# Layer 0's head joined to its attention phase, and the last attention computed with merged weights

**Profile.** One profiled execution on the slowest core, in us unless ns is written; L12 is line 12 of the kernel. 1 busy time (PEld: TensorE's weight loads), 2 busy tenths in 40 slices (PEclk: granted clock), 3 DMA queues, 4 the chain that ended last, 5 costly groups with the idle time before them and its releaser, 6 DMA issues. The chain is left out here.

```text
span 1740.7 us, 26473 instructions; the slowest of 8 cores (1726.3 to 1740.7 us)
## 1 busy us (share of the span) xinstructions
PE 1402.0 (81%) x9486; PEld 943.8 (54%) x9486; DVE 1279.8 (74%) x2332; ACT 925.0 (53%) x1485; POOL 383.0 (22%) x429
## 2 busy tenths in 40 slices
PE   0598997899899689969968299985865899667698
PEld 0477886455443244458855178872333687436455
DVE  7477888699799979967778378886956855385553
ACT  0477785677477768877716244434543332165121
POOL 4254553000000000023240168771003001002000
PEclk9999999899999899989989699997977897598699
DMA  8221221343345455688958377756000000000000
GB/s 247 70 74 62 75 85 49 121 170 121 133 157 182 167 176 180 200 283 295 303 177 266 116 195 201 193 146 198 35 1 25 14 14 1 0 1 25 1 1 24
DMA packets 106945, 208.26 MB, mean 120 GB/s; under 512 B 14016, under 2 KB 51904, under 8 KB 105792
## 3 DMA queue, kind: packets, MB, share of 16 engines
q1 hardware_dynamic: 106816, 206.58, 37.4%
HBM read 133.07 MB, written 73.40 MB: 119 GB/s over the span
## 5 line engine op out<-in xcount | busy, mean ns | idle before, releaser
L1018 PE MATMUL q4c_ps_u<-X,wuT_high 128*128 128x512 f16 x384 | 115.4, 382 | 18.1 <-PEq L72 18.1
L1018 PE MATMUL q4b_ps_u<-X,wuT_high 128*128 128x512 f16 x384 | 115.5, 383 | 8.4 <-PEq L72 4.7
L1018 PE MATMUL q4a_ps_g<-X,wgT_high 128*128 128x512 f16 x384 | 115.6, 383 | 1.2 <-ACT X L1112 1.2
L2288 DVE TENSOR_REDUCE hmax<-q8a_ps_h 128x2 f32<-128x1024 f32 x64 | 75.2, 1219 | 5.5 <-PE q8a_ps_h L2202 5.2
L1561 PE MATMUL q4d_ps_d<-wdT_high,uq 128*128 128x256 f16 x384 | 66.3, 278 | 16.0 <-DVE uq L1506 16.0
L2012 ACT ACTIVATE mlstm_E<-mlstm_ps_a 128x512 f32<-128x512 f32 x96 | 57.2, 596 | 37.1 <-PE mlstm_ps_a L1950 21.4
L1018 PE MATMUL q4a_ps_g<-X,wgT_low 128*128 128x512 f16 x192 | 73.4, 382 | 0.0
L1018 PE MATMUL q4c_ps_u<-X,wuT_low 128*128 128x512 f16 x192 | 73.3, 382 | 0.0
L1018 PE MATMUL q4b_ps_u<-X,wuT_low 128*128 128x512 f16 x192 | 73.3, 382 | 0.0
L2079 DVE TENSOR_TENSOR mlstm_C<-mlstm_ps_qk,mlstm_E 128x512 f32<-128x512 f32 x96 | 65.4, 682 | 10.1 <-PE mlstm_ps_qk L1971 8.5
L1018 PEld LDWEIGHTS q4c_ps_u<-X,wuT_high 128*128 128x128 f16 x384 | 37.7, 98 | 64.4 <-issue 19.7
(11 more groups left out here) (630 smaller groups left out, 4320.8 us busy)
## 6 DMA issues: line engine op xcount, KB each, us to landing
units<-q4a_gate SPq DMA_DIRECT2D x24, 512.0 KB, 2.6
q4b_gate<-units SPq DMA_DIRECT2D x24, 512.0 KB, 4.3
units<-q4b_gate SPq DMA_DIRECT2D x24, 512.0 KB, 4.9
q4c_prod<-units SPq DMA_DIRECT2D x24, 512.0 KB, 4.4
units<-q4c_prod SPq DMA_DIRECT2D x24, 512.0 KB, 5.2
q4d_o<-units SPq DMA_DIRECT2D x24, 512.0 KB, 7.3
values<-q4d_vp SPq DMA_DIRECT2D x32, 260.0 KB, 4.7
mlstm_va<-values SPq DMA_DIRECT2D x32, 260.0 KB, 3.6
```

The costliest lines, as they stand in the source:

```text
L1018: mm = nc.tensor.matmul(out[:, b * TB:(b + 1) * TB], weights[:, h * H0 + j * P:h * H0 + (j + 1) * P], xp[:, (part * DH + h) * TB:(part * D ...
L2288: v.tensor_reduce(k.hmax[:, :].rearrange("p (f n) -> p f n", f=FC)[:, j:j + PAIR, c], ps_h[:, at:at + PAIR * TB].rearrange("p (f t) -> p f ...
```

**Old kernel.**

| what | value |
|---|---|
| time, median of 3 runs | 1751.62 us (1743.26 to 1753.25) |
| the profiled execution's own time | 1742.43 us |
| its span on the slowest core (all: 1726.3 to 1740.7) | 1740.7 us |
| TensorE matmul busy | 1402.0 us, 81% |
| VectorE busy | 1279.8 us, 74% |
| ScalarE busy | 925.0 us, 53% |
| GpSimd busy | 383.0 us, 22% |
| DMA | 208.26 MB, mean 120 GB/s |

**Reference program.**

```python
# residual step around every sub-layer: x = x + tanh(gate) * sublayer(layernorm(x)), 32 sequences of 256 x 256
def _L0_xattn_ref(event_f, img_f, Wq, bq, Wk, bk, Wv, bv):      # event_f = layernorm(x), img_f = context
    q = jnp.einsum('bnc,cd->bnd', event_f, Wq) + bq
    k = jnp.einsum('bnc,cd->bnd', img_f, Wk) + bk
    v = jnp.einsum('bnc,cd->bnd', img_f, Wv) + bv
    p_attn = jax.nn.softmax(jnp.einsum('bqc,bkc->bqk', q, k) * scale, axis=-1)
    return jnp.einsum('bqk,bkc->bqc', p_attn, v)

def lpbq_dequant(w):                                            # of the three weights of layer 0's feed-forward
    wb = w.reshape(O, I // BLOCK, BLOCK)                        # BLOCK = 32
    s = jnp.maximum(jnp.max(jnp.abs(wb), axis=-1, keepdims=True) / qmax, 1e-12)
    return (jnp.clip(jnp.round(wb / s), -qmax - 1.0, qmax) * s).reshape(O, I)

def _L3_xattn_ref(q, k, v, Wq, bq, Wk, bk, Wv, bv, Wo, bo):     # q = layernorm(x), k = v = context
    qp = jnp.einsum('bsd,ed->bse', q, Wq) + bq
    kp = jnp.einsum('bsd,ed->bse', k, Wk) + bk
    vp = jnp.einsum('bsd,ed->bse', v, Wv) + bv
    attn = jax.nn.softmax(jnp.einsum('bqd,bkd->bqk', qp, kp) * scale, axis=-1)
    out = jnp.einsum('bqk,bkd->bqd', attn, vp)
    return jnp.einsum('bsd,ed->bse', out, Wo) + bo
```

**Patch.**

- `phase_start` and the first `phase_ln` are gone. The attention phase of layer 0 loads its own weights first, then the context of sequence 0 and the first eighth of x, then the context of sequence 1 and the rest of x. It takes the statistics of x on VectorE (all of them ahead of the loop on that engine) and turns them into mean, reciprocal deviation and shift on GpSimd, in groups of 8 chunks.
- The three 4-bit weights are loaded in the loop; VectorE scales and rounds them in it, GpSimd divides and multiplies. They are turned in every second iteration from 8 on, no longer in 2 to 19.
- The last attention takes the form of layer 0's: query and key weights are multiplied into one matrix, value and output weights into another, ahead of the loop. The loop then has keys, values, scores and one output product, all in float16 parts. Its skewed loop is replaced by that of layer 0, unrolled.

```diff
-def phase_start(k, q4):
...
+    EVERY, SCALED, DIVIDED, ROUNDED, MULTIPLIED, TURNED = 8, 1, 4, 4, 7, 8
...
         def turning(n):
 
-            return divmod(n - 2, GROUPS) if 2 <= n < 2 + 3 * GROUPS else None
+            i, at = divmod(n - TURNED, EVERY)
+            return (i, at // 2) if 0 <= i < 3 and at % 2 == 0 else None
+
+        def due(n, first):
+
+            i, at = divmod(n - first, EVERY)
+            return i if 0 <= i < 3 and at == 0 else None
...
                 for b in range(NB):
                     wait(sp, ctx_split, b - 1)
                     sp.dma_start(ctxT[b % 2][:, :], k.ctxT[b]).then_inc(ctx_loaded[b % 2], 16)
+                    if b == 0:
+                        load_x(0)
+                    if b == 1:
+                        for g in range(1, k.NC // XG):
+                            load_x(g)
                     if b >= 2:
                         store(b - 2)
+                    if b in (2, 6, 10):
+                        sp.dma_start(w4[b // 4], q4[b // 4]).then_inc(w4_loaded[b // 4], 16)
...
+                def norms(g):
...
+                    pool.wait_ge(in_stat, (g + 1) * XG)
+                    pool.tensor_tensor(diff[:, :], st[:, :, 1], st[:, :, 4], ALU.subtract).then_inc(ln_step, 1)
+                    pool.tensor_tensor(mean, st[:, :, 1], st[:, :, 4], ALU.add).then_inc(ln_step, 1)
+                    pool.tensor_tensor(m2[:, :], st[:, :, 2], st[:, :, 5], ALU.add).then_inc(ln_step, 1)
...
+                    pool.wait_ge(ln_step, 11 * g + 9)
+                    pool.tensor_tensor(rstd, m2[:, :], c(-0.5), ALU.pow).then_inc(ln_step, 1)
+                    pool.wait_ge(ln_step, 11 * g + 10)
+                    pool.tensor_tensor(sh, mean, rstd, ALU.mult).then_inc(ln_step, 1)
+                    pool.wait_ge(ln_step, 11 * g + 11)
+                    pool.tensor_tensor(sh, c(1.0), sh, ALU.subtract).then_inc(ln_ready, 1)
...
                     if n == 0:
+                        norms(0)
                         pool.wait_ge(b_scaled, 2)
                     else:
                         add_bias(n - 1)
+                    if n == 1:
+                        for g in range(1, k.NC // XG):
+                            norms(g)
+                    if due(n, DIVIDED) is not None:
+                        w4_divide(due(n, DIVIDED))
+                    if due(n, MULTIPLIED) is not None:
+                        w4_multiply(due(n, MULTIPLIED))
...
+                x_low(0)
+                for n in range(XG // SC, NB):
+                    input_statistics(n)
                 for n in range(NB + 1):
...
+                    if on(n - 2):
+                        extremes(n - 2, k.xlow, ALU.min)
+                    if due(n, SCALED) is not None:
+                        w4_scales(due(n, SCALED))
+                    if due(n, ROUNDED) is not None:
+                        w4_round(due(n, ROUNDED))
...
+                pe.wait_ge(w_loaded, NW)
+                for m in range(DH):
+                    for h in range(DH):
+                        nc.tensor.matmul(ps_m[:, m * D:(m + 1) * D], WkT[:, h * D + m * P:h * D + (m + 1) * P], WqT[:, h * D:(h + 1) * D],
+                                         start=h == 0, stop=h == DH - 1)
...
+                for m in range(DH):
+                    for h in range(DH):
+                        mm = nc.tensor.matmul(ps_v[:, m * D:(m + 1) * D], Wv[:, h * D + m * P:h * D + (m + 1) * P], Wo[:, h * D:(h + 1) * D],
+                                              start=h == 0, stop=h == DH - 1)
+                mm.then_inc(merged, 1)
...
-                phase_start(k, (a["L0_wg"], a["L0_wu"], a["L0_wd"]))
-                phase_ln(k, "ln0")
```

More of the change, by code:

```diff
@@ L423, in _ @@
                         k_high(n + 1)
+                    if on(n - 1) and turning(n - 1):
+                        i, g = turning(n - 1)
+                        act.wait_ge(w4_turned, i * GROUPS + g + 1)
+                        a.activation(w4_parts[i][0][:, g * GROUP * P:(g + 1) * GROUP * P], ps_w4[:, 0:GROUP * P], ACT.Copy,
+                                     scale=W_SCALE).then_inc(w4h_ready, 1)
                     if on(n):
@@ L444, in _ @@
+                pool.wait_ge(consts, 2)
+                for t in (k.ident, k.identb):
+                    pool.affine_select(out=t[:, :], in_=t[:, :], compare_op=ALU.not_equal, fill=1.0,
+                                       base=0, pattern=[[-1, P]], channel_multiplier=1).then_inc(consts, 1)
+                for value, tile in fixed.items():
+                    pool.memset(tile[:, :], value).then_inc(zeroed, 1)
                 pool.memset(zero[:, :], 0.0).then_inc(zeroed, 1)
-                pool.wait_ge(zeroed, 1)
+                pool.wait_ge(zeroed, 1 + len(fixed))
@@ new lines, in phase_attention_with_output, with parts @@
+        moe_raw, moe_high, moe_split = list(k.ahead["moe"].values())[0:3], ph.sem("moe_high_ready"), ph.sem("moe_split")
+        part = iter(range(100))
+        def parts():
+            i = next(part)
+            return [ph.sb(f"halves{i}_{end}", [P, DH * D], F16) for end in ("high", "low")]
+        ctxT = [ph.sb(f"ctxT{i}", [P, DH * S]) for i in range(2)]
+        zero, xln, p = (ph.sb(n, [P, SC * D]) for n in ("zero", "xln", "p"))
+        ps_b = ph.ps("ps_b", [P, 512])
+        Wkp, Wvp = parts(), parts()
@@ new lines, in phase_attention_with_output @@
+        less, bvs, gbv = ph.sb("less", [P, P], F16), ph.sb("bv_spread", [P, DH * P]), ph.sb("gate_b", [P, D])
+        added, Bkq = ph.sb("added", [P, DH]), ph.sb("bkq", [P, DH])
+        shift = ph.sb("shift", [P, k.NC])
+        ctxp, vp = ([parts() for _ in range(2)] for _ in range(2))
+        xTp = [parts() for _ in range(2)]
+        kp, pTp = (parts() for _ in range(2))
+        negmax, rowsum, rs = ph.sb("negmax", [P, SC]), ph.sb("rowsum", [P, SC]), ph.sb("rs", [P, SC])
+        ps_xT, ps_k, ps_m, ps_v, ps_s, ps_pT, ps_o = (
+            ph.ps(n, [P, 512]) for n in ("ps_xT", "ps_k", "ps_m", "ps_v", "ps_s", "ps_pT", "ps_o"))
@@ L618, in natural_parts, with keys_left, rows @@
+                    mm.then_inc(k_done, 1)
+                def keys_left(n):
+                    pe.wait_ge(kh_ready, (n + 1) * DH)
+                    nc.tensor.matmul(ps_k[:, :], less[:, :], kp[0][:, :], start=False, stop=True, skip_group_check=True).then_inc(k_left, 1)
+                def rows(out, act, w, chunks=range(SC)):
+                    for c in chunks:
                         for h in range(DH):
                             for t, (i, j) in enumerate(TERMS):
-                                mm = nc.tensor.matmul(out[:, c * D:(c + 1) * D], act[j][:, h * S + c * P:h * S + (c + 1) * P],
-                                                      w[i][:, h * D:(h + 1) * D], start=h + t == 0, stop=h == DH - 1 and t == 2)
@@ new lines, in _ @@
+                mm.then_inc(merged, 1)
+                turn_x(0)
+                pe.wait_ge(wl_ready, 1)
+                keys(0)
+                turn_x(1)
+                keys_left(0)
+                pe.wait_ge(bv_ready, DH)
+                for h in range(DH):
+                    mm = nc.tensor.matmul(ps_b[:, D:2 * D], bvs[:, h * P:(h + 1) * P], Wo[:, h * D:(h + 1) * D], start=h == 0, stop=h == DH - 1)
+                mm.then_inc(merged, 1)
+                pe.wait_ge(wl_ready, 2)
+                for n in range(NB + 1):
+                    if on(n):
+                        pe.wait_ge(k_ready, (n + 1) * DH)
+                        pe.wait_ge(xT_ready, n + 1)
+                        wait(pe, p_ready, n * SC)
+                        rows(ps_s, xTp[n % 2], kp).then_inc(scored, 1)
+                    if on(n - 1):
+                        pe.wait_ge(pT_ready, n)
+                        pe.wait_ge(v_ready, n)
+                        wait(pe, x_added, (n - 1) * SC)
+                        rows(ps_o, pTp, vp[(n - 1) % 2]).then_inc(summed, 1)
+                    if on(n + 1):
+                        keys(n + 1)
+                    if on(n):
+                        pe.wait_ge(p_ready, (n + 1) * SC)
+                        wait(pe, pT_ready, n)
@@ L666, in body @@
[L666 to L675 removed]
+                        rows(ps_v, ctxp[n % 2], Wvp, range(1))
@@ L677, in _ @@
+                    if on(n + 1):
+                        keys_left(n + 1)
+                    if on(n):
+                        rows(ps_v, ctxp[n % 2], Wvp, range(1, SC)).then_inc(v_done, 1)
+                    if on(n + 2):
+                        turn_x(n + 2)
             @block.scalar
@@ new lines, in layernorm, with x_high @@
+                def layernorm(n):
+                    wait(act, x_turned, n)
+                    for j in range(SC):
+                        at = n * SC + j
+                        a.activation(xln[:, j * D:(j + 1) * D], cols(k.X, at * D, D), ACT.Identity, bias=cols(shift, at, 1),
+                                     scale=cols(k.rstd, at, 1)).then_inc(xln_ready, 1)
+                def x_high(n):
```

(71 more changed lines are left out.)

402 lines of the change are left out of this document (201 added, 201 removed).

**Forecast.** The head was taken as bound by the load of x, then serial statistics, barriers, attention weights and merging. Terms -34 + 8 - 5 = -31 us gave about 1721 us; 1724 was forecast, range 1708 to 1741.

**Effect.** Run time went down by 0.65%.

The changed kernel took 1741.12 us against 1753.25 us (medians of 13 runs each), a ratio of 0.9935, 95% interval 0.9909 to 0.9961. That is about 11 us less. Predicted were 1724 us, 28 less than the 1751.62 us known then. In some executions, of either kernel, the cores of one die show a lower granted clock and the time is some per cent longer; ratios and the last two rows of the table leave these out.

The account below looks back on a forecast made before the run.

Parts of the forecast that it names:

- 3 us of margin: Whole kernel: the sum gave about 1721 us, but 1724 was forecast, as bursts may also delay TensorE.
- Entering the loop, 34 us earlier: Head: merging goes under the load of x, statistics keep up, VectorE enters its loop at about 36 us rather than 70.
- Quantisation in the loop, 8 us: Layer 0's loop: three 4-bit weights cost VectorE some 4.3 us each, 13 us in all; 8 us charged given its spare time.
- The last attention, 5 us less: Last attention: built like layer 0's loop, with weights merged ahead, it takes 59 us rather than 64.6.
- The strongest way to the other side: VectorE and GpSimd bursts slow each other, loop gives back 35 us, merge lengthens last attention by 5 us: 1758 us.

**Why the prediction was wrong.**

Forecast were 1724 us, 28 us less than the 1751.62 us measured until then. It was made up of layer 0's loop entered 34 us earlier, 8 us given back in it, 5 us less for the last attention, and 3 us of margin. Measured was about 11 us less. The direction was right and the size was not.

The main cause: layer 0's loop gave back 26 of the 30 us that the head had won, where 8 had been charged. By the medians of the cores the first of its 32 scaling steps (one for each sequence) came at 49.6 us rather than 79.5, the last at 291.2 rather than 295.3. Of the 26 us 2.4 lie between the first and the second step, 10.1 between the second and the third, behind GpSimd's norms, and 13.6 in the 29 passes after that, where the quantisation costs 20.8 and the new turning gives 7.2 back.

- **Entering the loop, 34 us earlier.** Measured: 29.9, and in part by luck. The step said that the statistics keep up with the load of x, and that VectorE enters its loop at 36 us. They did not keep up: VectorE did the first 8, then stood until 28.00 us behind the merging of the weights and the first turned x, and took the remaining 56 in 18.38 us. It entered its loop at 47 us, 11 later than forecast. What made up for most of it was a wait that the forecast had not counted: before the change VectorE, ready at 70 us, waited 6.67 us more for the first score. In the list of an engine work waits for what stands ahead of it, not for its data.
- **GpSimd's norms: a term that was missing.** The prediction listed them nowhere. Seven groups of norms, twelve small operations and 4.3 us each, stand in GpSimd's list ahead of the split of sequence 2's context, from 31.39 to 61.8 us. The step from the second to the third sequence took 17.9 us instead of 7.9. With the same norms done wide on VectorE it took 9.5 us, the 29 passes stayed at 215.4 us, and the loop ended 6 us earlier (cores 2 to 7). With the norms spread over GpSimd's passes the gap closed too (8.5 us), but the passes grew from 215.1 to 222.0 us: mostly moved, not removed.
- **Quantisation in the loop, 8 us.** This is the term that was mis-sized most. With the quantisation left out the 29 passes took 194.3 instead of 215.1 us, so it costs 20.8 us. The prediction worked out 13 us of VectorE work and took part of it as hidden in VectorE's idle time. The work measured 6.2 to 6.4 us a weight, some 19 us for three, since cast and clamp took 1.70 and 1.79 us beside GpSimd's operations rather than 0.94 and 0.96. And the idle time was not there to be used: with the weights turned in every second pass both engines are nearly full (without the quantisation TensorE was busy 98% of the passes and VectorE 93%, before the change 95% and 84%). The bursts also cost clock: behind one of them TensorE had stood for 3 us and then ran 3.4 us at half of its clock, which happened twice in the passes on most cores (about 1.5 us each) and never before the change. Taking out GpSimd's division and multiplication alone won nothing on the median core (215.9 us) and about 2.6 us where the clock fell as often: most of the cost comes with VectorE's part.
- **A gain in the loop that was not foreseen.** Without the quantisation the passes took 194.3 us against 201.5 before, 7.2 less. Before, a pass with a turning took about 7.9 us and one without 6.4; afterwards a pair of one with and one without took 6.7 and 6.9. So it lies in the passes that turn weights. Whether their spacing gave it, or the new place of the copy in ScalarE's list, was not tested apart. The description of the kernel before counts 18 such passes and lets them run from 2 to 19; there are 12 of them, 2 to 13. The sum did not use that number.
- **The last attention, 5 us less.** From norm to norm it took 66.5 to 69.3 us before and 65.4 us on seven of eight cores after, so 1 to 4 us. With the old form put back beside the new head the median core took 2.1 us more. The mechanism was right, and so was the size where the clock was equal (66.5 us for the old form and 61.8 for the merged one, both at 0.86). What the sum left out is that the granted clock falls with the new form (0.78 over the stage, from 0.82 to 0.88). Its 64.6 us for the old form were one core's.

On the typical core this adds up: the loop ends 4.1 us earlier, 1.3 us of it are lost again before the first product of layer 0's feed-forward, and the attention gives 1 to 4 us; the median core gained 4.8 us in the profiled executions, and 2.5 over all runs by medians (3.9 by means). The other 8 to 9 us of the measured gain lie in the slowest core, which sets the time. It stood 14.9 us above its run's median core before and 7.7 us after; 19 of 23 runs before had at least one core more than 8 us above that kernel's median core, 5 of 11 after. With the old last attention beside the new head it was 3 of 10, so the rarer slow cores don't hang on the merged attention. The kernels with shorter loops had it again in 6 of 6 (norms spread over GpSimd's passes) and 6 of 7 (norms wide on VectorE), and so were no faster than the changed kernel, though their median cores were 3.8 and 2.0 us quicker. Traces of such cores show a lower granted clock in a stretch. Either it is 0.81 for 100 us and longer in layer 0's projections, which costs 8 to 10 us; or it is 0.80 rather than 0.86 from 1330 to 1500 us, in the slowest core of either profiled execution, where a phase that the change leaves as it was took 189 us rather than 173. Some of that came back in the phases behind: 10 us were left after, 13 to 17 before. What decides which core it strikes, and so whether the change itself brought those 8 to 9 us, was not settled.

The strongest way to the other side had named bursts on VectorE and GpSimd that slow each other and a loop that gives back 35 us. That was closer than the 8 us of the sum: the loop gave back 26. But 10 of them came from the norms, which it didn't name, and the attention did not become longer.

**What to carry to other kernels.**

Work moved under a load is free only on an engine whose list has nothing urgent behind it: seven groups of norms cost GpSimd 30 us and held up a split that the loop needed, while one wide set on VectorE, with a square root on ScalarE, cost 2.7 us. Before work is hidden in an engine's idle time, ask what the pass will look like once the rest of the change is in: here VectorE had been busy 84% of the passes, and 93% once the turning was looser, before any of the new work was in. And where the time is that of the slowest of eight cores, compare the median core too: here 8 of 11 us lay outside the typical core.

**What the runs showed of the hardware.**

- Layer 0's projections took either 423 to 426 us at a mean granted clock of 0.96 to 0.97, or 433 to 435 at 0.91, on single pairs of cores and, without the quantisation, on all eight. In the slower case the clock stood at 0.81 from 480 to 580 us with TensorE busy all the time (core 2 with the last attention put back), which is neither of its two levels (1.2 and 2.4 GHz), and at 1.00 from 380 to 430 and from 690 to 740 us. The Trainium skill, TensorE: Matmul & The Clock Gate, in the section on seeing it yourself, describes a peak-current limit that takes a whole die to 13/16 of the clock. The value agrees (0.81); with the last attention put back, only cores 2 and 3 of the die were at 0.81, while cores 0 and 1 were at 1.00 in the same stretch.
- GpSimd took 1.64 to 1.67 us for a power of 128x8 elements and 0.20 to 0.21 us for nearly all other operations on the same shape.
- A cast of 128x1536 elements on VectorE took 0.94 us while GpSimd was idle and 1.70 us beside its operations, which grew from 1.16 to 1.75 us. A clamp of the same size took 0.96 us alone and 3.41 us beside a GpSimd operation of 3.42.
- After TensorE had stood for 3 us in the loop, its granted clock was 0.51 for the next 3.4 us (17 matmuls, where 38 had been done in 4 us at 1.00). Each such stretch cost the loop about 1.5 us.
